# State space stage of a hybrid block: the dt preparation moved from VectorE to GpSimd, its projections issued earlier, and w-1 made by ScalarE

### What is the reference?

```python
dts = jnp.einsum('bkrl,kdr->bkdl', dts, dt_projs_weight)
A = -jnp.exp(A_logs.astype(jnp.float32)).reshape(K, D, N)
dt = jax.nn.softplus(dts.astype(jnp.float32) + dt_projs_bias.astype(jnp.float32)[None, :, :, None])
...
def step(h, inp):
    dtt, ut, bt, ct = inp
    dA = jnp.exp(dtt[..., None] * A)
    h = h * dA + (dtt * ut)[..., None] * bt[:, :, None, :]
    y = jnp.einsum('bkdn,bkn->bkd', h, ct)
    return (h, y)
```

### What does the change do?

All two-input operations of the dt preparation inside the loop go to GpSimd: the four that VectorE had (spE = (w - 1) - e, dt = spL + relu, spE = dt\*u, tL = dt - tH) stand there with the two that it had already (log1p_sum, dtu_low). The first of them was one instruction with three terms; here ScalarE makes w - 1 in place of w, and GpSimd subtracts. The preparation of the very first half stays on VectorE. The projections z of a half begin seven slots ahead of it, the exponential follows at the last unit of the half before, the other positions move to units 0 to 9, the B and C projections change their slots, and the load of the next udup also waits for a sum.

```diff
--- before.py
+++ after.py
@@ -26,7 +26,8 @@
 BU = NBLK * UNITS
 NH_ST, N_HC = 3, 6
 
-AT_EXP, AT_LOG, AT_REST, AT_LOGSUM, AT_SUM, AT_U, AT_HI, AT_UHI, AT_LO, AT_ULO = 4, 5, 5, 5, 7, 8, 8, 9, 10, 8
+AT_EXP, AT_LOG, AT_HI, AT_UHI = -1, 0, 6, 8
+AT_REST, AT_LOGSUM, AT_SUM, AT_U, AT_LO, AT_ULO = 0, 1, 3, 5, 7, 9
 TURN = 6
 DMA = 16
 ONE = 1
@@ -66,6 +67,7 @@
         wz = sb("wz", [2 * R + 1, 2, NBLK, 2, BLK])
         a_log = sb("a_log", [128, K * C // D8])
         a_neg = sb("a_neg", [128, K * C // D8])
+        minus_one = sb("minus_one", [128, 1])
         ds_k = sb("ds_k", [128, NBLK, K])
         ds_sum = sb("ds_sum", [128, NBLK])
         dmask = sb("dmask", [128, 2, 32])
@@ -105,8 +107,8 @@
             "xn_done", "sel_rounded", "wbc_done", "exp_a_done", "a_done", "dsum_done", "ddiag_done"))
         z_full, dts_ready, bc_ready = (sem(n) for n in ("z_full", "dts_ready", "bc_ready"))
         u_loaded = sem("u_loaded")
-        sp_abs, sp_relu, sp_exp, sp_w, sp_ln, sp_c, sp_m, dt_done = (sem(n) for n in (
-            "sp_abs", "sp_relu", "sp_exp", "sp_w", "sp_ln", "sp_c", "sp_m", "dt_done"))
+        sp_abs, sp_relu, sp_exp, sp_w, sp_ln, sp_w1, sp_c, sp_m, dt_done = (sem(n) for n in (
+            "sp_abs", "sp_relu", "sp_exp", "sp_w", "sp_ln", "sp_w1", "sp_c", "sp_m", "dt_done"))
         dt_hi, dt_lo, dtu_done, dtu_hi, dtu_lo, pdt_loaded, pdu_loaded = (sem(n) for n in (
             "dt_hi", "dt_lo", "dtu_done", "dtu_hi", "dtu_lo", "pdt_loaded", "pdu_loaded"))
         dt_bcast, dtu_bcast, decay_done, dbu_done, scan_done, hc_done, sum_done, y_free = (sem(n) for n in (
@@ -125,12 +127,12 @@
             return [(first, ("z", h, 0)), (first + 4, ("z", h, 1))]
 
         SLOT_JOBS = sorted(
-            [job for h in range(1, HALVES + 1) for job in z_jobs(h, (h - 1) * 2 * HU + 1 if h != 2 else 27)]
-            + bc_jobs(0, 1, 7, 11, 15) + bc_jobs(0, 3, 19, 23, 33, 37)
-            + [(137, ("dts", 1, 0)), (141, ("dts", 1, 1))]
-            + bc_jobs(1, 0, 149, 153, 157, 167) + bc_jobs(1, 2, 171, 175, 179, 183) + [(187, ("bc", 1, 1, 0, 0))])
+            [job for h in range(2, HALVES + 2) for job in z_jobs(h, (h - 1) * 2 * HU - 7)]
+            + bc_jobs(0, 1, 1, 5, 9, 13) + bc_jobs(0, 3, 17, 21, 31, 35)
+            + [(133, ("dts", 1, 0)), (137, ("dts", 1, 1))]
+            + bc_jobs(1, 0, 145, 149, 159, 163) + bc_jobs(1, 2, 167, 171, 175, 179))
         FIRST_JOBS = [("dts", 0, 0), ("dts", 0, 1), ("z", 0, 0), ("z", 0, 1)] + [
-            ("bc", 0, k, j, half) for k in (0, 2) for j in range(2) for half in range(2)] + [("bc", 0, 1, 0, 0)]
+            ("bc", 0, k, j, half) for k in (0, 2) for j in range(2) for half in range(2)] + [("z", 1, 0), ("z", 1, 1)]
         FIRST_BANKS = (pz, py)
         JOBS = len(SLOT_JOBS)
 
@@ -140,11 +142,19 @@
 
         def ahead(job):
 
-            return job[0] != "z" and job[1] == 1 or job[0] == "z" and job[1] == HALVES
+            return job[0] != "z" and job[1] == 1 or job[0] == "z" and job[1] >= HALVES
 
         def sum_steps(p):
 
             return (2 * p + 5, 2 * p + 6) if p % (UNITS // 2) == 0 else (2 * p + 4, 2 * p + 5)
+
+        def prep_at(img, u, at, has_next):
+
+            h, at_u = divmod(u, HU)
+            ahead_by = 1 if at >= 0 else 2
+            if at_u == at % HU and (h + ahead_by < HALVES or has_next):
+                return img * HALVES + h + ahead_by
+            return None
 
         def steps(eng, step, last_step):
 
@@ -219,6 +229,7 @@
 
 
                         sp.wait_ge(dtu_done, b * HALVES + h + 1)
+                        sp.wait_ge(sum_done, ONE + (b * NBLK + blk) * (UNITS // 2) + 1)
                         nb, nblk = (b, blk + 1) if blk < NBLK - 1 else (b + 1, 0)
                         load_u(nb, nblk, b * NBLK + blk + 1)
                     stack(b * HALVES + h + 1, 1 - pair)
@@ -417,7 +428,7 @@
 
             deviation(0, 0, 1)
             act.wait_ge(s_w, 18 * DMA)
-            act.wait_ge(s_ms, 5)
+            act.wait_ge(s_ms, 6)
 
             def prep_free(prep, first):
 
@@ -463,6 +474,9 @@
                 nc.scalar.activation(spW[:], spE[:], ACT.Identity, bias=1.0).then_inc(sp_w, 1)
                 act.wait_ge(sp_w, prep + 1)
                 nc.scalar.activation(spL[:], spW[:], ACT.Ln).then_inc(sp_ln, 1)
+                if not first:
+                    act.wait_ge(sp_ln, prep + 1)
+                    nc.scalar.activation(spW[:], spW[:], ACT.Identity, bias=minus_one[:]).then_inc(sp_w1, 1)
 
             def split_dt(prep, first):
                 act.wait_ge(dt_done, prep + 1)
@@ -501,6 +515,7 @@
                     split_dt(0, True)
                     split_dtu(0)
             act.wait_ge(s_a, 1)
+            sp_exponent(1)
 
             def step(img, u, has_next, b, v):
                 decay(img, u)
@@ -509,17 +524,14 @@
                         z_copy(img, job, img * JOBS + len(FIRST_JOBS) + n)
                 if v % UNITS == 3 and v > 3:
                     y_out(b, v // UNITS - 1)
-                h, at_u = divmod(u, HU)
-                if h < HALVES - 1 or has_next:
-                    prep = img * HALVES + h + 1
-                    if at_u == AT_EXP:
-                        sp_exponent(prep)
-                    elif at_u == AT_LOG:
-                        sp_log(prep, False)
-                    elif at_u == AT_HI:
-                        split_dt(prep, False)
-                    elif at_u == AT_UHI:
-                        split_dtu(prep)
+                if prep_at(img, u, AT_EXP, has_next) is not None:
+                    sp_exponent(prep_at(img, u, AT_EXP, has_next))
+                if prep_at(img, u, AT_LOG, has_next) is not None:
+                    sp_log(prep_at(img, u, AT_LOG, has_next), False)
+                if prep_at(img, u, AT_HI, has_next) is not None:
+                    split_dt(prep_at(img, u, AT_HI, has_next), False)
+                if prep_at(img, u, AT_UHI, has_next) is not None:
+                    split_dtu(prep_at(img, u, AT_UHI, has_next))
 
             def last_step():
                 y_out(B - 1, NBLK - 1)
@@ -533,6 +545,7 @@
                 nc.vector.memset(t[:], 0.0).then_inc(s_ms, 1)
             for p in range(2):
                 nc.vector.memset(dts[p][:], 1.0).then_inc(s_ms, 1)
+            nc.vector.memset(minus_one[:], -1.0).then_inc(s_ms, 1)
 
             def group_stats(turn, first, count):
 
@@ -595,24 +608,18 @@
             dve.wait_ge(s_exA, 1)
             nc.vector.tensor_scalar(a_neg[:], a_neg[:], -1.0, None, ALU.mult).then_inc(s_a, 1)
 
-            def log1p_rest(prep):
-                dve.wait_ge(sp_w, prep + 1)
+            def first_log1p_rest():
+                dve.wait_ge(sp_w, 1)
                 nc.vector.scalar_tensor_tensor(spE[:], spW[:], -1.0, spE[:], ALU.add, ALU.subtract).then_inc(sp_c, 1)
 
-            def dt_sum(prep):
-                dve.wait_ge(sp_m, prep + 1)
-                dve.wait_ge(sp_relu, prep * 2 + 2)
+            def first_dt():
+                dve.wait_ge(sp_m, 1)
+                dve.wait_ge(sp_relu, 2)
                 nc.vector.tensor_tensor(spR[:], spL[:], spR[:], ALU.add).then_inc(dt_done, 1)
-
-            def times_u(prep, pair, stage):
-                dve.wait_ge(dt_done, prep + 1)
-                dve.wait_ge(u_loaded, (stage + 1) * 2 * DMA)
-                v = udup[:] if pair == 0 else rows(udup[:])
-                shape = (lambda t: t) if pair == 0 else (lambda t: t.rearrange("p (w h) -> p w h", h=HH))
-                nc.vector.tensor_tensor(shape(spE[:]), shape(spR[:]), v, ALU.mult).then_inc(dtu_done, 1)
-
-            def dt_low(prep):
-                dve.wait_ge(dt_hi, prep + 1)
+                dve.wait_ge(dt_done, 1)
+                dve.wait_ge(u_loaded, 2 * DMA)
+                nc.vector.tensor_tensor(spE[:], spR[:], udup[:], ALU.mult).then_inc(dtu_done, 1)
+                dve.wait_ge(dt_hi, 1)
                 nc.vector.tensor_tensor(tL[:].bitcast(F32R), spR[:], tH[:], ALU.subtract).then_inc(dt_lo, 1)
 
             def scan_input(b, u):
@@ -637,11 +644,9 @@
             dve.sem_inc(dbu_done, ONE)
             dve.sem_inc(scan_done, ONE)
             group_stats(1, 1, B - 1)
-            log1p_rest(0)
+            first_log1p_rest()
             group_norm(1, 1, B - 1)
-            dt_sum(0)
-            times_u(0, 0, 0)
-            dt_low(0)
+            first_dt()
             scan_input(0, 0)
 
             def step(img, u, has_next, b, v):
@@ -650,56 +655,73 @@
                 elif has_next:
                     scan_input(img + 1, 0)
                 scan(img, u)
+
+            steps(dve, step, lambda: None)
+
+
+        @block.gpsimd
+        def _(pool):
+            def log1p_rest(prep):
+                pool.wait_ge(sp_w1, prep)
+                nc.gpsimd.tensor_tensor(spE[:], spW[:], spE[:], ALU.subtract).then_inc(sp_c, 1)
+
+            def log1p_sum(prep):
+                pool.wait_ge(sp_ln, prep + 1)
+                pool.wait_ge(sp_c, prep + 1)
```

(51 more changed lines are left out.)

### Where does the old version spend its time?

One profiled execution on the slowest core, in us unless ns is written; L12 is line 12 of the kernel. 1 busy time (PEld: TensorE's weight loads), 2 busy tenths in 40 slices (PEclk: granted clock), 3 DMA queues, 4 the chain that ended last, 5 costly groups with the idle time before them and its releaser, 6 DMA issues. The chain is left out here.

```text
span 2746.9 us, 26800 instructions
## 1 busy us (share of the span) xinstructions
PE 2416.8 (88%) x9474; PEld 1043.6 (38%) x9474; DVE 1829.7 (67%) x1421; ACT 1032.5 (38%) x1180; POOL 1161.4 (42%) x454
## 2 busy tenths in 40 slices
PE   7987889877899777998777879999997899999998
PEld 3422233322333223332222125554541255555554
DVE  4799999999999999999999454545453511111111
ACT  2444444444444444444443325544542311111111
POOL 0577786877776887777887100000000300000000
PEclk9998899988899889998789579999996799999999
DMA  4111111121111112211111304224223020101010
GB/s 98 25 45 39 31 39 33 39 63 38 39 32 40 31 39 51 50 39 31 39 31 31 81 25 104 62 54 111 51 69 96 2 59 21 49 20 47 17 49 15
DMA packets 43315, 126.07 MB, mean 46 GB/s; under 512 B 11240, under 2 KB 12200, under 8 KB 42792
## 3 DMA queue, kind: packets, MB, share of 16 engines
q1 hardware_dynamic: 43176, 124.32, 18.3%
HBM read 32.99 MB, written 9.50 MB: 15 GB/s over the span
## 5 line engine op out<-in xcount | busy, mean ns | idle before, releaser
L690 POOL TENSOR_TENSOR hc<-hst,bc 128x1024 f32<-128x1024 f32 x384 | 1000.2, 2609 | 347.2 <-DVE hst L634 325.7
L634 DVE TENSOR_TENSOR_SCAN hst<-pda,dbu 128x1024 f32<-128x1024 f32 x384 | 873.2, 2274 | 1.0 <-DVE dbu L625 1.0
L481 ACT ACTIVATE pda<-pda,a_neg 128x1024 f32<-128x1024 f32 x384 | 417.0, 1086 | 512.6 <-PE pda L317 505.6
L625 DVE TENSOR_TENSOR dbu<-pdtu,bc 128x1024 f32<-128x1024 f32 x384 | 461.1, 1201 | 47.8 <-PE pdtu L304 47.3
L304 PE MATMUL pdtu<-pdu,sel 128*128 128x512 f32 x768 | 337.9, 525 | 145.3 <-DVE dbu L625 122.4
L317 PE MATMUL pda<-pdt,sel 128*128 128x512 f32 x768 | 321.5, 504 | 82.9 <-DVE hst L634 81.1
L345 PE MATMUL py<-hc,ssum 128*32 128x256 f32 x3072 | 359.2, 542 | 4.2 <-POOL hc L690 4.2
L1650 DVE SCALAR_TENSOR_TENSOR termA<-pA,b,gA 128x1024 f32<-128x1024 f32 x16 | 20.5, 1284 | 462.7 <-PE pB L1515 462.7
L1557 ACT ACTIVATE hid<-ph,b 128x1024 f32<-128x1024 f32 x96 | 107.0, 1114 | 450.9 <-PE ph L1499 450.9
L317 PEld LDWEIGHTS pda<-pdt,sel 128*128 128x128 f32 x768 | 132.0, 215 | 341.6 <-DVE hst L634 247.8
L304 PEld LDWEIGHTS pdtu<-pdu,sel 128*128 128x128 f32 x768 | 144.4, 219 | 299.5 <-DVE dbu L625 238.5
(11 more groups left out here) (203 smaller groups left out, 2450.6 us busy)
## 6 DMA issues: line engine op xcount, KB each, us to landing
pdt<-tH SPq DMA_DIRECT2D x48, 256.0 KB, 3.8
pdt<-tL SPq DMA_DIRECT2D x48, 256.0 KB, 4.9
pdu<-spW SPq DMA_DIRECT2D x48, 256.0 KB, 4.8
pdu<-spL SPq DMA_DIRECT2D x48, 256.0 KB, 5.1
stack<-hi SPq DMA_DIRECT2D x64, 128.0 KB, 2.4
stack<-lo SPq DMA_DIRECT2D x64, 128.0 KB, 2.4
gA<-gates_scratch SPq DMA_DIRECT2D x16, 512.0 KB, 4.5
udup<-xy SPq DMA_DIRECT2D x24, 256.0 KB, 5.2
```

The source lines that it names most:

```text
L481: nc.scalar.activation(pda[u % 2][:], pda[u % 2][:], ACT.Exp, scale=a_neg[:, g:g + 1]).then_inc(decay_done, 1)
L625: nc.vector.tensor_tensor(dbu[u % 3][:], pdtu[:], bc[:, k, 0, :], ALU.mult).then_inc(dbu_done, 1)
L634: nc.vector.tensor_tensor_scan(o(hst[u % NH_ST]), o(pda[u % 2]), o(dbu[u % 3]), 0.0, ALU.mult, ALU.add).then_inc(scan_done, 1)
L690: nc.gpsimd.tensor_tensor(hc[u % N_HC][:], hst[u % NH_ST][:], bc[:, k, 1, :], ALU.mult).then_inc(hc_done, 1)
```

### What were the times without the change?

| what | value |
|---|---|
| median of 3 runs | 2744.81 us (2741.16 to 2744.92) |
| profiled execution, its own time | 2748.68 us |
| its span | 2746.9 us |
| busy in the span: PE, DVE, ACT, POOL | 2416.8, 1829.7, 1032.5, 1161.4 us |
| hc multiply on POOL, L690, x384, mean | 2609 ns |
| scan on DVE, L634, x384, mean | 2274 ns |
| dbu multiply on DVE, L625, x384, mean | 1201 ns |
| 300 to 500 us: PE, DVE, POOL busy; PE clock | 177.38, 193.93, 152.84 us; 0.92 |
| 500 to 700 us: PE, DVE, POOL busy; PE clock | 158.62, 199.25, 156.81 us; 0.87 |
| 700 to 900 us: PE, DVE, POOL busy; PE clock | 180.06, 184.95, 145.75 us; 0.89 |
| 900 to 1100 us: PE, DVE, POOL busy; PE clock | 152.66, 199.58, 160.67 us; 0.87 |
| 1100 to 1300 us: PE, DVE, POOL busy; PE clock | 179.53, 197.05, 152.89 us; 0.94 |
| 1300 to 1500 us: PE, DVE, POOL busy; PE clock | 150.83, 200.00, 158.31 us; 0.84 |

### Did it help?

The kernel now needs 4.5% less time.

The changed kernel takes 2617.63 us (median of 5 runs, 2610.38 to 2636.03) against 2744.81 us: the medians differ by 127 us, and the ratio over the single executions is 0.9552 (95% interval 0.952 to 0.9583), about 4.5% faster.

A forecast was written before the change was run, and what follows sets the result against it. The prediction took VectorE to pace the state space stage, with GpSimd as full and TensorE a near second limit. 124 gained less 58 for late copies and 18 for TensorE left 48 us: 2697 us, range 2650 to 2738.

The forecast's parts named there:

- The pace and the gross gain: State space stage: VectorE sets the pace, 3.32 us a unit; four operations off it give 124 us over 23 halves.
- GpSimd's load: State space stage: undisturbed multiplies of 2.39 us, 22 a half, ask 52.6 us of GpSimd, as much as VectorE's 53.1.
- the copies for the next half: End of each half: eight copies after GpSimd's sixteenth instruction take 10 us, next first dbu 2.5 us late, 58 us lost.
- TensorE as a second limit: State space stage: TensorE, 75 to 90% busy at clock 0.84 to 0.94, becomes a near second limit, some 18 us lost.
- The other side: State space stage: full GpSimd holds back hc, TensorE's lower clock adds, each half 1 us longer, about 2770 us; slower 0.11.

### Why was the prediction wrong?

**The main cause.** VectorE set the pace of the state space stage, and the change took four operations of 1.3 to 1.6 us off it in each of 23 halves. VectorE's busy time fell by 123.4 us. By the medians all of that reached the end: the kernel went from 2744.81 to 2617.63 us, 127 us less. In the profiled pair nearly all of it did, 112.7 us. With the four operations put back on VectorE and the new timetable kept, the kernel took 2732.67 us, 0.4% under the kernel before. So the move of the operations makes the gain, and the timetable alone does not. A faster clock of TensorE does not explain it either: in the old kernel VectorE was idle in the stage for only 27.3 us (before dbu 23.2, before scans 1.0, before the moved operations 3.1), and its two instructions of a unit take as long in both kernels. So 27.3 us is all that a faster TensorE could have given it, and in the changed kernel its idle time was longer, 41.6 us.

**The pace and the gross gain: right.** The forecast took 3.32 us for a unit (one dbu multiply and one scan on VectorE) without preparation, and 124 us for what leaves VectorE. An undisturbed half of the changed kernel, sixteen units, takes 53.1 us, 16 times 3.32, and 123.4 us left.

**GpSimd's load: right.** The forecast said that a multiply takes 2.39 us once VectorE's operations with all operands in SBUF are gone, and that 22 instructions of a half just fit. The mean fell from 2609 to 2386 ns and went back to 2607 ns with the operations back on VectorE. The Trainium skill, "SBUF — State Buffer", section "SBUF: two separate sides", says that a VectorE operation with two SBUF inputs and a GpSimd operation exclude each other at a shared port pair. The trace agrees: a multiply beside such an operation took 4.02 us against 2.38, and beside the scan, which reads one input from PSUM, 2.38. That GpSimd has no slack to speak of did no harm that the medians show: with three of its six operations left out the time stayed at 2617.02 us.

**The step that failed: the copies for the next half.** dt and dt\*u of the next half are each split into a high part and a low part, the remainder, and eight DMAs copy the parts to where TensorE reads them. The forecast put the end of GpSimd's sixteenth instruction, the low part of dt\*u, at 38 us into the half (measured 37.6), added 10 us for issue and landing of the copies, and so made the next half's first multiply 2.5 us late, 58 us in all. It counted all eight copies behind that instruction. They do leave so in the old kernel, where the low part of dt, which the first four wait for, comes last; there the way from the last low part to the broadcast took 11.3 to 13.2 us. The new timetable makes the low part of dt two units earlier than that of dt\*u: it is ready seven microseconds ahead, its four copies go first, and only four are left behind the last low part. From there to the broadcast that needs them it took 7.2 us or less in an undisturbed half (6.6 to 6.9 us where the preparation ran two units later and the broadcast waited for the copies each time), and TensorE waited for these copies 2.3 us in the whole run. VectorE's idle time before the first multiply of the 23 halves was 3.4 us against 2.2 in the old kernel, so the term was about 1 us, not 58. With the one wait moved that sends the eight in a row, the way took 11.7 us, that idle time was 64.4 us and the kernel took 2723.18 us: the mechanism was a real one, and the order in which the two low parts are made kept it away.

**TensorE as a second limit: not shown.** The forecast put 18 us on it. The profiled pair has 14.3 us more idle time on VectorE, which is near in size, but that execution was the slowest of five, and the medians differ by 127 us, more than the 123.4 us that left VectorE: they leave nothing for this term. Nor is the idle time shown to be TensorE's. With three of GpSimd's six operations left out, and TensorE's work the same, VectorE's idle time before dbu and the scans was 25.0 us against 41.6 in the changed kernel, and TensorE's own wait for hc 4.2 us against 16.6, so a late hc from the full GpSimd fits as well. The term was argued with a granted clock of 0.84 to 0.94, and that part did not hold: in the stage the clock rose to 0.96 to 0.99 between 300 and 1300 us. Before 1400 us TensorE ran at 1.2 GHz for 297 us in the old kernel, 239 us with the operations back on VectorE, 225 us with the copies in a row, 259 us with the preparation two units later and 109 us in the changed kernel. TensorE's pauses of over 1 us, from the first scan to 1400 us, came to 113, 103, 102, 128 and 18 us in the same order; in the slower runs it waited for dbu behind an extra operation, or for a copy, 1.9 to 4.4 us at a stretch. The Trainium skill, "TensorE: Matmul & The Clock Gate", section "What's actually happening", says that the clock follows how busy TensorE has been lately. By the pauses the runs agree in direction, if not in a strict order: the four slow kernels have much of both, the changed one little. With three of GpSimd's operations left out the time at 1.2 GHz was 34 us, and the median stayed the same as with 109 us, so the last part of the clock's rise bought no time that the medians show.

**The other side.** The forecast's way to a slower kernel, GpSimd holding hc back for longer than the rings bear, did not come: TensorE's waits for hc between 120 and 1600 us grew only from 4.2 to 16.6 us. What does turn the change into a loss is the place of the preparation: two units later, on the same engines, the kernel took 2761.52 us, with TensorE waiting 103.1 us for the copies and ScalarE waiting for the last low part before it may overwrite its input.

**The sum.** 124 - 58 - 18 = 48 us was forecast. The profiled pair shows 123.4 - 14.3 = 109 us of its 112.7, with the wait for the copies inside the 14.3; the medians differ by 127 us, as the profiled execution of the changed kernel was its longest. Without the term for the copies the forecast's sum is 106 us, or 2639 us, outside its range of 2650 to 2738 us and still 21 us above the measured median; that rest is about the 18 us put on TensorE.

### What carries over to other kernels?

Here one engine was busy for 92 to 100% of a stage, and the work moved off it came back one for one, even though the other engine takes 1.7 times as long for it, because each result was there before its reader. So write down for each result of the moved chain when it will be ready and when its reader needs it. Size a transfer by how many copies are in the queue ahead of it in the new order, and not in the old one. A schedule that ends just in time is fragile: a shift of two units (6.6 us) or one moved semaphore wait cost 144 and 106 us here.

### What was not expected of the hardware?

- The granted clock rose when TensorE had more to do for each microsecond: 0.87 to 0.96 at 500 to 700 us, with 720 and 805 matmuls in PE busy times of 158.62 and 160.24 us of 200. What differed was the length of the pauses: over 1 us each, 113 us in the old kernel and 18 us in the changed one from the first scan to 1400 us, where the busy share of the whole stretch was 84 and 85%.
- The product with udup takes 2665 ns on GpSimd on average against 2372 to 2393 ns for the other five. It alternates: 2.38 to 2.43 us where udup is read in order, 2.87 to 2.92 us in the halves of the other pair, which read it by columns (one element in 32).
- The time of one copy depends on its company: the median time to landing of the two kinds of copies to pdu fell from 4.8 and 5.1 us to 3.7 and 4.3 us once those to pdt had gone ahead, and with the eight in a row again it was 4.7 and 4.9 us.
